# Second pass of the first self attention: GpSimd issues the stores of finished products, SyncE keeps the loads

## What was changed

In `attend` the stores of a group's products are issued by GpSimd, among its copies of values (`gather`) and its additions of the bias: at the third step of the next group, or at its last step where the store is that of a batch's first group. SyncE keeps the loads of the stacks and of x; before the load of x it waits for the last copy of the batch's last group, as before, but no longer issues four stores ahead of it.

```diff
@@ attend, block.gpsimd
+            def store(n):
+                b, g = divmod(n, GB)
+                if g == 0 and b:
+
+                    pool.wait_ge(outed, TB * b)
+                pool.wait_ge(copied, 2 * n + 2)
+                for h in range(GH):
+                    c, row = divmod((g * GH + h) * DH, P)
+                    pool.dma_start(zT[row:row + DH, c, :], zs[32 * h:32 * h + DH, n % 2, :]).then_inc(stored[n % 2], 16)
+
             gather(0)
             pool.wait_ge(w_loaded, all_w)
             for step in range(STEPS * B + END):
@@
                 if tile := due(step, OUT + 3, OUT_GAP):
                     bias(*tile)
+                if 1 <= n <= NG and u == (U - 1 if n > 1 and n % GB == 1 else 2):
+                    store(n - 1)
 
@@ attend, block.sync
-            def store(n):
-                b, g = divmod(n, GB)
-                if g == 0 and b:
-
-                    sp.wait_ge(outed, TB * b)
-                sp.wait_ge(copied, 2 * n + 2)
-                for h in range(GH):
-                    c, row = divmod((g * GH + h) * DH, P)
-                    sp.dma_start(zT[row:row + DH, c, :], zs[32 * h:32 * h + DH, n % 2, :]).then_inc(stored[n % 2], 16)
-                if g == GB - 1 and b:
-
-                    sp.wait_ge(normed, TB * b)
-                    sp.dma_start(later_x[:], x_dram[b * S:(b + 1) * S].rearrange("(t p) d -> p t d", p=P)).then_inc(x_loaded, 16)
+            def load_x(b):
+
+                sp.wait_ge(normed, TB * b)
+                sp.dma_start(later_x[:], x_dram[b * S:(b + 1) * S].rearrange("(t p) d -> p t d", p=P)).then_inc(x_loaded, 16)
@@
             for n in range(NG):
                 if n + 2 < NG:
                     load(n + 2)
-                store(n)
+                b, g = divmod(n, GB)
+                if g == GB - 1 and b:
+                    sp.wait_ge(copied, 2 * n + 2)
+                    load_x(b)
```

## What the kernel has to compute

```python
def attention(x, ctx, Wq, Wk, Wv, Wo, bo, heads):      # heads = 20, dh = 16
    ...
    q = fq_sym(x @ Wq)
    k = fq_sym(ctx @ Wk)
    v = fq_sym(ctx @ Wv)
    ...
    scores = jnp.einsum('bhnd,bhmd->bhnm', q, k) * dh ** (-0.5)
    w = jax.nn.softmax(scores, axis=-1)
    w = fq_zero(w)
    out = jnp.einsum('bhnm,bhmd->bhnd', w, v)
    out = out.transpose(0, 2, 1, 3).reshape(b, n, c)
    return out @ Wo + bo
...
h = attention(layer_norm(x, ln1_g, ln1_b), layer_norm(x, ln1_g, ln1_b), Wq1, Wk1, Wv1, Wo1, bo1, heads)
x = x + h
```

## Baseline

| | before |
|---|---|
| median of 3 runs | 2777.7 us (2734.57 to 2794.44) |
| profiled execution, its time | 2740.87 us |
| profiled execution, its span | 2739.2 us (cores 2704.5 to 2739.2) |
| TensorE, VectorE, ScalarE, GpSimd busy | 84%, 69%, 64%, 15% of the span |
| DMA queues with data | 1, hardware_dynamic: 62583 packets, 112.21 MB, 17.7% of 16 engines |
| stores `zs` to `zT` | 80 of 64.0 KB, 5.3 us from issue to landing (median) |
| loads of stacks from `ints` | 40 of 384.0 KB, 12.3 us |
| loads of `later_x` | 3, 6.5 / 9.1 / 10.0 us (shortest, median, longest) |
| GpSimd's addition of the bias to `later_x` | 24 of 855 / 864 / 1316 ns (shortest, median, longest) |

### Its profile

One profiled execution on the slowest core, in us unless ns is written; L12 is line 12 of the kernel. 1 busy time (PEld: TensorE's weight loads), 2 busy tenths in 40 slices (PEclk: granted clock), 3 DMA queues, 4 the chain that ended last, 5 costly groups with the idle time before them and its releaser, 6 DMA issues. The chain is left out here.

```text
span 2739.2 us, 26581 instructions; the slowest of 8 cores (2704.5 to 2739.2 us)
## 1 busy us (share of the span) xinstructions
PE 2289.7 (84%) x8620; PEld 869.6 (32%) x8620; DVE 1877.1 (69%) x2694; ACT 1744.1 (64%) x2689; POOL 414.0 (15%) x399
## 2 busy tenths in 40 slices
PE   6998994999999999968889999985438988986797
PEld 3454772111111111111134343343023465223344
DVE  1287333999999999967789998975962111872414
ACT  1222442999999999979999999891942111453202
POOL 1021003211112160000010100101930003000001
PEclk9999996555555555559999999997569965896797
DMA  5011202111121211201122222210141004103000
GB/s 152 15 39 45 76 1 51 34 39 39 27 50 39 46 39 27 35 23 32 32 38 43 48 36 53 36 39 1 77 137 42 0 1 105 38 9 97 15 0 10
DMA packets 62722, 113.92 MB, mean 42 GB/s; under 512 B 11323, under 2 KB 47227, under 8 KB 57563
## 3 DMA queue, kind: packets, MB, share of 16 engines
q1 hardware_dynamic: 62583, 112.21, 17.7%
HBM read 78.14 MB, written 26.12 MB: 38 GB/s over the span
## 5 line engine op out<-in xcount | busy, mean ns | idle before, releaser
L946 PE MATMUL s1m_ps_rows<-s1m_mks,s1m_mqs 48*128 48x512 bf16 x1280 | 658.9, 617 | 103.3 <-DMA s1m_mks<-ints 39.3
L957 DVE TENSOR_REDUCE s1r_ntops<-s1m_ps_rows 128x1 f32<-128x1024 f32 x640 | 724.1, 1204 | 22.8 <-PE s1m_ps_rows L946 22.8
L963 ACT ACTIVATE s1m_ps_rows<-s1m_ps_rows,s1r_ntops 128x1024 f32<-128x1024 f32 x640 | 697.8, 1090 | 28.3 <-DVE s1r_ntops L957 28.3
L1307 ACT ACTIVATE s1a_w<-s1a_ps_keys 128x1024 f32<-128x1024 f32 x640 | 593.6, 1129 | 21.3 <-PE s1a_ps_keys L1218 16.5
L1322 DVE TENSOR_SCALAR s1a_wq<-s1a_w 128x1024 bf16<-128x1024 f32 x640 | 435.7, 704 | 74.8 <-ACT s1a_w L1307 72.3
L1218 PE MATMUL s1a_ps_keys<-s_arena 128*128 128x512 bf16 x1280 | 376.3, 386 | 32.4 <-ACT s1a_w L1307 22.4
L946 PEld LDWEIGHTS s1m_ps_rows<-s1m_mks,s1m_mqs 48*128 48x128 bf16 x1280 | 82.5, 107 | 679.3 <-ACT s1m_ps_rows L963 617.6
L1232 PE MATMUL s1a_ps_z<-s1a_wq,s1a_vs 128*32 128x512 bf16 x1280 | 128.3, 391 | 33.7 <-DVE s1a_zs L1328 19.5
L1218 PEld LDWEIGHTS s1a_ps_keys<-s_arena 128*128 128x128 bf16 x1280 | 91.3, 98 | 192.9 <-ACT s1a_w L1307 116.5
L2586 DVE TENSOR_REDUCE s2a_halves<-s2a_ps_m 128x1 f32<-128x512 f32 x160 | 101.8, 684 | 49.0 <-PE s2a_ps_m L2473 47.8
L963 ACT ACTIVATION_READ_ACCUMULATOR s1m_ps_rows<-s1m_ps_rows,s1r_ntops 128x1 f32 x640 | 124.5, 195 | 0.0
(11 more groups left out here) (296 smaller groups left out, 3073.8 us busy)
## 6 DMA issues: line engine op xcount, KB each, us to landing
s_arena<-ints SPq DMA_DIRECT2D x40, 384.0 KB, 12.3
ints<-s1m_stage SPq DMA_DIRECT2D x12, 768.0 KB, 7.9
s1m_mqs<-ints SPq DMA_DIRECT2D x20, 384.0 KB, 5.3
s1m_mks<-ints SPq DMA_DIRECT2D x20, 384.0 KB, 6.9
s1x_X<-in_x_dram SPq DMA_DIRECT2D x4, 1280.0 KB, 17.7
x<-s1x_X SPq DMA_DIRECT2D x4, 1280.0 KB, 10.1
s_arena<-s1a_zs SPq DMA_DIRECT2D x80, 64.0 KB, 5.3
exps<-k1s_e SPq DMA_DIRECT2D x8, 640.0 KB, 3.0
```

The costliest lines, as they stand in the source:

```text
L946: last = nc.tensor.matmul(ps[:, m % 4, c * 512:(c + 1) * 512], qs[n % 2][:, h, t * P:(t + 1) * P], ks[n % 2][:, h, c * 512:(c + 1) * 512], ...
L957: dve.tensor_reduce(ntops[:, m:m + 1], ps[:, m % 4, :], AX_X, ALU.max, negate=True).then_inc(topped, 1)
L963: act.activation(ps[:, m % 4, :], ps[:, m % 4, :], ACT.Exp, bias=ntops[:, m:m + 1], accum_out=sums[:, m:m + 1]).then_inc(exped, 1)
L1307: act.activation(w[:, n % 4, :], ps_s[:, n % SB, :], ACT.Exp).then_inc(exped, 1)
```

## Forecast, written ahead of the run

The prediction took ScalarE to bound the second pass (145.02 of 150 us busy). Its terms summed to -2.4 to +8 us on about 2740, so no change; it forecast 2752 us, range 2725 to 2798.

## On the chip

New time over old: 1.003, so close to no change.

The kernel after takes 1.003 times as long as the kernel before, with a 95% interval of 1.0018 to 1.0042: about 8 us more on 2742. The medians of all runs are 2748.81 us against 2742.19 us, of 7 runs each. It is slower, by little, and beyond the uncertainty of the measurement.

The account below looks back on a forecast made before the run.

Parts of the forecast that it names:

- The 80.1 us: SyncE's stores waiting for the output projection: looks costly, but loads behind them wait for a whole group anyway.
- the 18 loads: Loads behind stores on SyncE: 18 waits of up to 29.2 us, with another group of about 30 us to land in.
- x would be issued up to 2.4 us earlier: End of the stage: four stores hold SyncE's queue 2.36 us before x; without them x can land up to 2.4 us earlier.
- -2.4 to +8 us on about 2740, so no change: Whole kernel: x's earlier landing at the end set against later stores at batch boundaries and the pass's end.
- Some 2 us: Lateness supposed for stores at each batch boundary and the pass's end, behind x; up to 8 us lost.
- four places: Three batch boundaries within the second pass and its end, where the output projection waits for stores with little slack.
- Three boundaries within the pass: Batch boundaries in the second pass where the projection waits for stores, each perhaps landing some 2 us later.
- The strong way to slower: Second pass: GpSimd's issuing disturbs VectorE, 80 stores at 1.24 us each, 99 us, about 2840 us.

## Afterwards

### Why the prediction was wrong

The main cause of the measured outcome: taking the stores off SyncE's queue let the load of x start ahead of them, and x's 1280 KB then made the four small stores late, for which the output projection waits. The kernel after took 1.003 times as long as before, 8 us more. With the order alone swapped, and SyncE still issuing everything, the stores took 11.2 instead of 7.6 us to land at the first boundary between batches with an x (before group 10, counted from 0; the second is before group 15), and the second pass took 619.3 instead of 608.5 us from its first to its last exponential (616.4 us in the kernel after). With the stores left to GpSimd and x issued half a group earlier they landed in 7.4 us, and both groups behind a load of x were back from 33.1 and 31.7 us to 29.7 us. This is shown for the pass; the time of the whole kernel with x early, 1.0033 of before (0.9998 to 1.0067), is too uncertain to confirm it.

Point by point:

- That taking the stores off SyncE starts almost no load of the stacks earlier was right. The 80.1 us that SyncE had waited for the output projection went, and its wait ahead of the 18 loads grew from 394.7 to 529.4 us.
- That x would be issued up to 2.4 us earlier, and that the stores would then come behind x, was right in direction, and both terms were in the sum. The step that failed is the size and the balance of the two, "-2.4 to +8 us on about 2740, so no change": the gain was none and the loss was certain. The gain was counted as possible in full beside the loss, but the end of the pass has one chain, and it goes through the later of the two transfers. There x landed 8.3 instead of 9.1 us behind VectorE's last copy of products, 0.8 us earlier and not 2.4, as its own transfer, now in flight with all four stores, took 8.3 instead of 6.6 us. And x no longer held the first addition; the stores did, with TensorE waiting 9.40 us for them instead of 5.13: the end grew by 3.5 us (57.3 to 60.8) where up to 2.4 us had been set down as gained.
- "Some 2 us" for the stores' lateness was too low. From first issue to last landing they took 11.1 and 10.6 instead of 7.6 and 7.8 us at the two boundaries, and 8.0 instead of 4.1 us at the end: 2.8 to 3.9 us later. That the sum's upper bound of +8 us lies near the measured 8 us is luck: it took four places at 2 us each, and there were three with more.
- Three boundaries within the pass were named as places of the loss. Only two have a load of x beside the stores. At the first one, before group 5, the stores landed in 6.9 us, against 7.3 before, and that group kept its 29.7 us.
- What a wait of TensorE costs beyond its own length was left out. On core 3, at the first boundary with an x, the clock granted in the 3.2 us behind the wait of 2.01 us was 0.56, mostly the 1.2 GHz level, ScalarE ran dry, and group 10 grew by 3.1 us (29.7 to 32.8). The second boundary tells the two costs apart. There TensorE stood idle for 1.6 to 2.0 us on all eight cores. On the four on which the next 3 us kept a clock of 1.00, group 15 grew by 1.1 to 1.3 us; on the four with 0.56 to 0.76 it grew by 2.8 to 3.0 us. The length of the wait alone does not decide which: the clock fell on core 3 after 1.73 us and held on core 7 after 1.83 us. By the Trainium skill, "TensorE: Matmul & The Clock Gate", section "Part 1: The HAM clock gate (the "warmup" mystery)", the clock is gated by how busy the engine is. The trace agrees in so far as at these two boundaries the clock fell behind 12 of the 16 waits, on core 3 at the first with the engine busy for 2.97 of the 5 us ahead, and stayed at 1.00 on every core in the kernels in which TensorE did not wait there (before, where it was busy for 4.69 of the same 5 us, with x early, and with x issued after the stores' landing).
- The sum after the fact, by means of eight cores: groups 10 and 15 together 65.1 instead of 59.4 us, so 5.7 us; groups 6, 11 and 16 together 102.26 instead of 100.64 us, so 1.6 us; and 3.5 us at the end (median): 10.8 us in the profiled executions, within the ratio's 4.9 to 11.5 us on 2742. Of these the 1.6 us are not shown to come from the change.
- The strong way to slower, GpSimd's own work disturbing VectorE for up to 99 us, did not happen. GpSimd was busy 60.5 us more, and the mean rounding of weights on VectorE took 706 instead of 704 ns.

The predicted time, 2752 us, lay close to the measured 2748.81 us. But it had been set there for the scatter of the runs of before, and not by a loss: the text forecast no change.

### What to carry to other kernels

When an issuing queue is relieved, ask which transfers it had kept apart by its order: a large load that was issued behind small stores may now start ahead of them, and what someone waits for is the last small one. Put a large load where nothing else is awaited (here half a group earlier, as its buffer was free by then: the end of the pass took 55.9 instead of 60.8 us), rather than as soon as the queue is free. And with two transfers joining in one chain, write down both landing times and take the later one, instead of adding the gain of one to the loss of the other.

### What the runs showed of the hardware

- A signal that GpSimd's program gives behind its transfers does not mean that they are issued. When SyncE's load of x was made to wait for such a signal, it was released 1.33 us after the first of four stores had begun, in issues that the trace shows for 3.63 us, so a large load was still issued ahead of the last ones, and the last store landed 11.0 us behind the first issue. A wait for the stores' landing put x behind them, and they landed in 7.1 us.
- A queue of their own did not keep small stores from a large load. With 1280 KB issued 0.3 to 0.4 us ahead, the last of four 64 KB stores landed 11.1 us behind the first one's issue from GpSimd's queue and 11.2 us from SyncE's own; without it 7.4 us from GpSimd's queue.
- On the slowest core, GpSimd's time to issue one of these 64 KB stores varied from 484 to 1497 ns (median 782), against 507 to 585 ns for SyncE. At the end of the pass, where VectorE was idle, four took 1.91 us; at the boundaries, beside a busy VectorE, 3.63 us. The landings were no later for it: 6.9 us by GpSimd and 7.3 us by SyncE at the boundary before group 5, where no x is loaded.
- Groups 6, 11 and 16 have one step of 3.71 us that on some cores takes 4.6 to 5.4 us. On core 7 after, in group 6, TensorE had stood idle for 2.01 us and the granted clock then was 0.50, 1.2 GHz, for 2.5 us:

```profile
1418.00:1421.40 3.40, 1.56 (x6) 0.49 (x4) 3.30 (x8) 2.38 (x3) 0.87 (x1) 1.00 0.00 0
1421.40:1423.90 2.50, 2.27 (x8) 1.25 (x9) 2.47 (x6) 0.68 (x2) 0.00 (x0) 0.50 0.03 7
```

  In group 6 this fell on 2 of 8 cores before, on 6 after, on 3 with x behind GpSimd's signal, on 5 with the order alone swapped, on 3 with x half a group early and on 3 with x after the stores' landing. So it comes with and without the change, from one execution to the next perhaps. Whether the change makes it more frequent is left open.
